# A three-layer feature-interaction network with embedding gathers: one low-part subtraction moved by a slot, the transposes of a group moved ahead of a layer, the gathers dealt out as 11, 11, 11 and 6

### What does this kernel compute?

```python
e = jnp.stack([tbl_0[ids[:, 0]], ..., tbl_38[ids[:, 38]]], axis=1)      # [2048, 39, 16]
x0 = xk = e
for idx, (W, b) in enumerate([(w0, b0), (w1, b1), (w2, b2)]):           # W: [39, fk, 128]
    z = relu(jnp.einsum('bhd,bkd,hks->bsd', x0, xk, W) + b[None, :, None])
    if idx != 2:
        xk = z[:, :64, :]
        direct.append(z[:, 64:, :])
    else:
        direct.append(z)
logit = jnp.sum(jnp.concatenate(direct, axis=1), axis=-1)
h = jnp.concatenate([logit, dense_ctx], axis=1)
h = jnp.maximum(h @ W_top1 + b_top1, 0.0)
h = jnp.maximum(h @ W_top2 + b_top2, 0.0)
y = h @ W_top3
```

### What was edited?

The low part that GpSimd computes in layer 1 is that of slot 2 and no longer that of slot 1; VectorE computes the one of slot 1. The shares of the gathers are 11, 6, 11 and 11 in chunks 0, 1, 2 and 3 where they were 10, 9, 10 and 10, and 22 of the gathers of group 1 are issued ahead of the loop where it was 20. In chunk 1 TensorE transposes the next group ahead of layer 2's first slot, and no longer behind the plain tiles of its second.

```diff
 SPLITS = {0: [(0, 0, 2, V), (0, 2, 2, V)],
-          1: [(0, 0, 2, V), (1, 0, 2, G), (2, 0, 2, V), (2, 3, 1, V), (3, 0, 2, V), (4, 0, 2, V)],
+          1: [(0, 0, 2, V), (1, 0, 2, V), (2, 0, 2, G), (2, 3, 1, V), (3, 0, 2, V), (4, 0, 2, V)],
           2: [(0, 0, 2, G), (1, 0, 2, G), (2, 0, 2, G), (2, 3, 1, G), (3, 0, 2, G), (4, 0, 2, G)]}
...
-GATHERS_AHEAD = 20
-GATHERS_AT = [range(20, 30), range(30, F), range(0, 10), range(10, 20)]
+GATHERS_AHEAD = 22
+GATHERS_AT = [range(22, 33), range(33, F), range(0, 11), range(11, 22)]
...
-            def layer(n, slot, pos, lows, turn=None, turn_at=None):
+            def layer(n, slot, pos, lows):
...
-                    if k == turn_at:
-                        transpose_group(turn)
...
+                    if c == 1 and not last:
+                        transpose_group(bt + 1)
                     pe.wait_ge(summed2, chunk + 2)
-                    if c == 1 and not last:
-                        layer(2, slot, pos, lows, bt + 1, 1)
-                    else:
-                        layer(2, slot, pos, lows)
+                    layer(2, slot, pos, lows)
```

### Where does the old version spend its time?

The page is one execution under the profiler, slowest core; times in us unless marked ns, Lnnn a source line. Parts: engine busy times, 40 slices in busy tenths (PEclk is TensorE's granted clock), DMA queues, the critical chain, the costliest instruction groups (busy, mean ns, idle before and its releaser), DMA issues.

```text
span 2498.7 us, 27181 instructions
## 1 busy us (share of the span) xinstructions
PE 2390.8 (96%) x7840; PEld 1466.8 (59%) x7840; DVE 2229.2 (89%) x1358; ACT 1508.7 (60%) x1798; POOL 1690.2 (68%) x1093
## 2 busy tenths in 40 slices
PE   0499999999999999999999999999999999999999
PEld 0266666666666666666666666666666666666653
DVE  0599999999999999999999999999999999999960
ACT  0365666666566666656666666666666666666652
POOL 6468677676777777686777768677776777753340
PEclk9899999999999999999999999999999999999999
DMA  2887887777778778777887777788788778877610
GB/s 69 236 203 195 221 212 191 197 211 209 186 217 209 202 188 215 210 193 204 214 206 188 211 210 198 197 216 214 183 208 212 202 188 215 217 188 202 199 62 0
DMA packets 267897, 481.11 MB, mean 193 GB/s; under 512 B 20075, under 2 KB 42715, under 8 KB 267797
## 3 DMA queue, kind: packets, MB, share of 16 engines
q1 hardware_dynamic: 146950, 275.14, 42.5%
q10 hardware_dynamic: 100480, 200.29, 29.7%
q0 software_dynamic: 20448, 5.45, 1.7%
HBM read 470.96 MB, written 9.84 MB: 192 GB/s over the span
## 4 chain that ended last, share of the span: by engine, by line
PE 62%; issue 12%; POOL 11%; DMA 6%; DVE 5%; ACT 3%; POOLq 0%; SPq 0%; DVEq 0%; ACTq 0%
PE z L796 30%; PE z L775 30%; POOL emb L409 8%; DMA idx<-in_ids 4%; DVE prod L479 4%; POOL lo_parts L251 3%; PE z L897 1%; DMA x_pairs<-x_transposed 1%; PE xk L897 1%; ACT xk L631 1%; ACT hi_parts L610 1%; ACT stage L593 1%; PE direct L897 1%; DMA x_diag<-x_transposed 0%; ACT xk L630 0%
## 5 line engine op out<-in xcount | busy, mean ns | idle before, releaser
L479 DVE TENSOR_TENSOR prod<-x_pairs,xk 128x2048 f32<-128x2048 f32 x640 | 1435.6, 2281 | 120.1 <-PE z L796 63.5
L775 PE MATMUL z<-prod,w_plain 128*128 128x512 f32 (+2 forms) x2688 | 1264.7, 595 | 40.3 <-DVE prod L479 40.3
L251 POOL TENSOR_TENSOR lo_parts<-prod,hi_parts 128x1024 fp32r<-128x1024 f32 x384 | 916.9, 2388 | 477.5 <-ACT hi_parts L610 453.9
L610 ACT CAST hi_parts<-prod 128x1024 fp32r<-128x1024 f32 x766 | 797.0, 1048 | 707.5 <-DVE prod L479 498.4
L796 PE MATMUL z<-hi_parts,w_lo 128*128 128x512 f32 (+1 forms) x1536 | 851.0, 554 | 6.7 <-POOL lo_parts L251 5.9
L409 POOL DMA_INDIRECT emb<-in_tbl,idx x624 | 683.0, 1095 | 247.1 <-issue 174.2
L775 PEld LDWEIGHTS z<-prod,w_plain 128*128 128x128 f32 (+2 forms) x2688 | 510.4, 190 | 440.2 <-issue 365.8
L796 PE MATMUL z<-hi_parts,w_hi 128*128 128x512 f32 (+1 forms) x1536 | 611.0, 398 | 0.0
L796 PE MATMUL z<-lo_parts,w_hi 128*128 128x512 f32 (+1 forms) x1536 | 606.7, 395 | 0.0
L796 PEld LDWEIGHTS z<-hi_parts,w_lo 128*128 128x128 f32 (+1 forms) x1536 | 289.8, 189 | 221.6 <-issue 137.9
L796 PEld LDWEIGHTS z<-lo_parts,w_hi 128*128 128x128 f32 (+1 forms) x1536 | 292.3, 190 | 182.1 <-issue 141.9
(11 more groups left out here) (69 smaller groups left out, 651.5 us busy)
## 6 DMA issues: line engine op xcount, KB each, us to landing
x_pairs<-x_transposed SPq DMA_DIRECT2D x64, 2432.0 KB, 16.8
x_pairs<-x_transposed ACTq DMA_DIRECT2D x64, 2432.0 KB, 19.2
x_diag<-x_transposed SPq DMA_DIRECT2D x128, 546.0 KB
x_diag<-x_transposed ACTq DMA_DIRECT2D x64, 546.0 KB
x_pairs<-x_transposed SPq DMA_DIRECT2D x64, 256.0 KB, 20.0
emb<-in_tbl,idx POOLq DMA_INDIRECT x624
x_diag<-x_transposed SPq DMA_DIRECT2D x128, 78.0 KB
x_transposed<-stage SPq DMA_DIRECT2D x32, 156.0 KB
```

The source lines that it names most:

```text
L251: engine.tensor_tensor(lo_parts[0:rows, place:place + m, :], held[0:rows, at:at + m, :], hi, ALU.subtract).then_inc(done, 1)
L479: nc.vector.tensor_tensor(prod[0:rows, pos % RING, 0:n, :], a, xk.unsqueeze(1).broadcast_to([rows, n, N]), ALU.mult).then_inc(prod_ready, 1)
L610: nc.scalar.copy(hi_parts[0:rows, place:place + m, :], held[:, at:at + m, :]).then_inc(hi_ready, 1)
L775: return nc.tensor.matmul(z[n][:], w, held[0:rows, i, :], start=first, stop=last)
```

### How fast was the old version?

| | us |
|---|---|
| median of three runs | 2498.95 (2496.39 to 2502.61) |
| profiled execution | 2500.42, its span 2498.7 |
| TensorE (PE) busy | 2390.8 (96% of the span) |
| VectorE (DVE) busy | 2229.2 (89%) |
| GpSimd (POOL) busy | 1690.2 (68%) |
| ScalarE (ACT) busy | 1508.7 (60%) |
| 624 gathers on GpSimd | 683.0 |
| 384 low parts of two tiles on GpSimd | 916.9 |

### What happened to the run time?

The edit cost 0.67% of the run time.

The kernel after takes 2516.8 us (median of 8, 2513.93 to 2518.39) where the kernel before takes 2500.04 us (median of 8): a ratio of 1.0067, 95% interval 1.0056 to 1.0078, slower by 16.8 us. The spans of the profiled executions differ by 2514.9 - 2498.7 = 16.2 us.

The account below looks back on a forecast made before the run. The prediction took TensorE to bound the kernel, with a stall on GpSimd in chunk 2. An eleventh gather there adds 14 x 1.25 = 17.5 us, other terms nothing, giving 2516 us, between 2502 and 2523.

Parts of the forecast that it names:

- The main cause: Chunk 2 on GpSimd: an eleventh gather adds 0.95 and a gap of 0.30, 1.25 us, straight in front of layer 2's low parts.
- The stall and its size: Layer 2 of chunk 2: TensorE's 1.05 us stall is GpSimd's lateness and grows to 2.3 us in each of 14 groups.
- The moved low part in chunk 2: GpSimd's slot 2 low part takes about 2.4 us, ends at 1344, before the indices; first gather stays at 1346.5.
- The long gather: Chunk 2 on GpSimd: one of the ten gathers takes 3.01 us, behind indices that land at 1346.5.
- The rival: Long gather or index load leaves chunk 2's chain, the 1.05 us stall goes, 15 us, to 2484 us; chance of faster 0.09.
- Chunks 0 and 3: GpSimd's low part 2.5 us later plus one more gather count nothing, as waits for ScalarE are about 4 us.
- The transposes: On TensorE: they only change places among its work, with no effect on the time counted.
- Adding up: Chunk 2: one more gather's 1.25 us in each of 14 groups gives 17.5 us.

### Why the prediction came out right

**The main cause** is the eleventh gather of chunk 2. GpSimd works in order, and layer 2's low parts stand right behind the gathers; TensorE, busy without a gap in the other chunks, takes those low parts as they come. One more gather is 1.25 us in front of them. The stretch from layer 2 of chunk 2 (from one layer-1 activation to the next) went from 36.85 to about 38.09 us, by 1.24 us, in 13 of the 14 groups that gather there: 13 x 1.24 = 16.1 us, where the spans of the profiled executions differ by 16.2 and the medians by 16.8. With the new dealing of the gathers alone the kernel took 2516.0 us, as with the whole change; with the whole change but ten gathers in chunk 2 it took 2497.88 us, as before; with nine in chunk 2 of the old kernel, 2483.43 us.

**The stall and its size.** It was forecast that the 1.05 us by which this stretch exceeded the 35.80 us of the others was GpSimd's lateness, and that it would grow to 2.3 us in each of 14 groups, 17.5 us in total. It is 38.09 - 35.80 = 2.29 us. The run with nine gathers in the old kernel shows the other side: the stretch took 35.80 us, and 14.5 us were won where 14 x 1.05 is 14.7. Less than the 1.25 us of that gather is won in a group, as only 1.05 us of the lateness had reached TensorE.

**The moved low part in chunk 2.** It was to fit in front of the indices, behind whose landing the gathers start. It does: it ends at 1352.60, and GpSimd still waits 2.04 us for the indices (5.03 before). Counted from the start of the layer-1 activation ahead of chunk 1's layer 2, the first gather starts at 1354.64 - 1327.09 = 27.55 us, and before at 1346.50 - 1318.56 = 27.94 us.

**The long gather.** It was taken to keep its 3.01 us, behind indices that land when they did. Neither stayed: in the group that was read it took 3.40 us and the first gather began 0.39 us earlier, so that the low parts begin when the sum said (43.51 us into the group, 42.24 before). That the two cancel was not forecast, so this step came out right with a cause that the forecast lacked.

The traces show that it is no accident. In chunk 2 the long gather ends 0.56 us after the start of the layer-1 activation on ScalarE with which the stretch begins: at 1355.80 against 1355.24 before, at 1364.33 against 1363.76 after, at 1344.62 against 1344.06 with nine gathers, and at 1354.76 against 1354.20, as the seventh gather, with the low part alone moved. In every group of all these traces it is 0.55 to 0.58 us, whenever the gather begins. In the 14 groups of the kernel before, the wait for the indices was 4.32 to 5.18 us, and that wait and the long gather together were 8.02 to 8.05.

So what counts is the number of gathers behind the long one, at 1.25 us each: layer 2's low parts begin 5.56 us into the stretch with four behind it and 6.84 with five. With three behind it they begin at 4.32, as early as in the chunks without a stall. VectorE does the same work there each time, in the kernel after and then in the kernel before:

```profile
1361.15 2.35 DVE L251 TENSOR_TENSOR lo_parts<-prod,hi_parts 117x1024 fp32r<-117x1024 f32 x2
1363.42 0.68 DVE L530 TENSOR_REDUCE logit<-z 128x32 f32<-128x512 f32 x1
```

```profile
1352.63 2.35 DVE L251 TENSOR_TENSOR lo_parts<-prod,hi_parts 117x1024 fp32r<-117x1024 f32 x2
1354.90 0.68 DVE L530 TENSOR_REDUCE logit<-z 128x32 f32<-128x512 f32 x1
```

These are layer 0's two low parts and a reduction. The long gather is under way during them and ends 0.23 and 0.22 us after the reduction (1364.10 and 1355.58). That VectorE's work holds it is not shown, as no run changed that work.

**The rival,** that the long gather or the index load would leave the chain and the kernel would come to 2484 us, did not decide the time, but it happened in one group of the kernel after. There the long gather was the seventh, four were left behind it, and the stretch took 36.84 us, as before. That is why 13 groups and not 14 carry the loss.

**Chunks 0 and 3.** A low part 2.5 us later and one gather more were counted as nothing there, on waits of about 4 us for ScalarE ahead of layer 2. The run of the whole change with ten gathers in chunk 2 (11 in chunks 0 and 3, and the time of before) shows the zero is right, but it was close. The first low parts of layer 2 in chunks 3 and 0, in the kernel before and then in the kernel after:

```profile
1396.41 7.38 POOL L251 TENSOR_TENSOR lo_parts<-prod,hi_parts 128x1024 fp32r<-128x1024 f32 x3 [4.43 <-ACT hi_parts L610]
...
1432.21 7.37 POOL L251 TENSOR_TENSOR lo_parts<-prod,hi_parts 128x1024 fp32r<-128x1024 f32 x3 [3.68 <-ACT hi_parts L610]
```

```profile
1406.16 7.38 POOL L251 TENSOR_TENSOR lo_parts<-prod,hi_parts 128x1024 fp32r<-128x1024 f32 x3 [0.70 <-ACT hi_parts L610]
...
1442.03 7.31 POOL L251 TENSOR_TENSOR lo_parts<-prod,hi_parts 128x1024 fp32r<-128x1024 f32 x3
```

Of waits of 4.43 and 3.68 us before, 0.70 and none are left; in chunk 0 the forecast's own terms, 2.5 + 1.25 = 3.75 us, were already a little over the 3.68. There the low parts begin 4.32 us into the stretch before and 4.39 after. A twelfth gather in chunk 0 would put them at about 4.39 + 1.25 = 5.64, close to where chunk 2's stand with ten gathers and cost 1.05 us (5.56). That is an estimate; it was not run.

**The transposes.** The argument was that they only change places in TensorE's work. The zero was right: their stretch took 36.68 us before and 36.67 after. The argument was incomplete: they also need the rows of the last gather, and the move brings that need about 3.4 us forward. Beside the later low part it is harmless in this change because chunk 1 has only six gathers. With nine there and both moves, TensorE idled 4.21 us at the transposes of the group that was read and the kernel took 2577.35 us, although the low part moved alone took 2499.94 us and the transposes moved alone 2497.46 us. In that group the last gather left GpSimd at 1361.53 and the transposes began at 1368.55; with the low part alone moved it was 1318.38 and 1325.42. So the rows are there 7.0 us after GpSimd has issued the gather, and a sum over engine busy times does not show this.

**Adding up.** GpSimd's own time for a gather, 0.94 us and a gap of 0.30 us, carried the sum. That a gather for 128 rows costs GpSimd time at all agrees with the Trainium skill, "DMA: Bandwidth & Descriptors", section "SWDGE vs HWDGE vs iDMA", by which DMAs issued from GpSimd have their descriptors computed by its cores in software.

### What carries over to other kernels?

In a program that runs in order, spread side work by the slack of each place, not evenly: here the place with the late start (chunk 2, whose gathers wait for the indices) took 1.05 us of stall with ten gathers, 2.29 with eleven and none with nine. Look at how long the engine waits just before its next urgent work; where that wait is gone, the next item is paid. Look too for a fixed point in the chain (here the end of the long gather), as a start ahead of it can shift by tenths of a microsecond and change nothing. When a consumer is moved forward, compare its new time with the landing of its last producer, not only with its issue.

### What did the runs show of the hardware?

TensorE's clock fell after an idle time of 4.21 us in a kernel that otherwise keeps it full. The stretches of the kernel with nine gathers in chunk 1 and both moves, around the transposes and then once TensorE had been busy again:

```profile
1368.50:1375.00 6.50, 6.45 (x18) 3.62 (x19) 1.41 (x1) 3.83 (x7) 3.91 (x3) 0.74 0.28 66
1375.00:1385.00 10.00, 10.00 (x36) 6.48 (x36) 7.50 (x4) 4.16 (x4) 5.29 (x3) 1.00 0.39 88
```

The mean granted clock was 0.74 in the first, a mixture of the levels of 1.2 and 2.4 GHz, and 1.00 in the second. The chunk lost 6.1 us by a wait of 4.21, so the slower clock and what followed from it are up to 1.9 us on top. After the idle times of 0.81 us (low part moved alone) and 1.16 us (kernel after) the stretches show 1.00. This agrees with the Trainium skill, "TensorE: Matmul & The Clock Gate", section "Part 1: The HAM clock gate", by which the clock is set by how busy TensorE has been of late and activity releases the throttle.

A small transfer landed late where the DMA engines were busy. The load of the indices, in the kernel before (and nearly alike in all runs):

```profile
DMA to landing us min/median/max: 1.7/7.8/8.3
```

At the start, with less else under way, it took 1.7 us; the 14 loads inside the loop, at a DMA share of about 0.8, took 7.5 to 8.3. No run changes the load of the DMA engines alone, so that it makes the difference is not shown. In the kernels before and after this landing, and not the low part of layer 1, fixes when chunk 2's first gather starts (a wait of 5.03 and 2.04 us); when the last one is issued is fixed by the long gather, as told above.

A gather does not always take the same time of its issuing engine. Of 624 in the kernel before most took 0.94 us, and 45 took over 1.2 us, up to 3.71. Each of the 385 long ones inside the loop, in the eight traces and in every chunk, ended 0.21 to 0.24 us after a reduction on VectorE (`TENSOR_REDUCE`, 0.68 us, behind layer 0's low parts), and no gather of 0.94 us was under way during one of these reductions. It is a coincidence in time that no run took apart, but it tells where in the chunk a gather will be long: in the kernel after a gather begun 3.17 us ahead of the reduction's end took 3.40 us.
